# A fused attention and expert layer: the decode of a tile's experts moved behind the other tile's coefficients

### What does this kernel compute?

```python
h = silu(x_n @ W_up.T + b_up) @ W_down.T + b_down          # [tokens, 128]
q = (h @ W_q.T)                                            # 8 heads, two halves
sim = einsum('pbthn,hkpn->pbthk', q, keys)                 # 45 keys per half
scores, idx = top_k(sim, 8)                                # top keys of each half
all_scores = sx[..., :, None] + sy[..., None, :]           # 64 sums per head
sc, pk = top_k(all_scores, 8)                              # best 8 of 64
indices = all_indices[pk]                                  # ix * 45 + iy, of 2048 experts
z = silu(einsum('btd,bthkd->bthk', h, down_embed[indices]) * softmax(sc))
out = einsum('bthk,bthkd->btd', z, up_embed[indices])
```

### Which lines change?

In every turn that has tiles A, B and Ct (B being tile 1 to 29), `decoded_behind` is true. In these turns VectorE does the numbers of the best sums, the decode and the gates of the slots after `coef_parts` and `attended`; both norms come ahead of `best_keys`; `hot_T` comes last, after `searches` and `residual`. ScalarE's `expert_exp(B)` goes between the second and third coefficient copies. GpSimd takes `rest(B)` (zll) behind the best sums of Fw, and starts zl after the next turn's `columns`. TensorE takes the slots' transposes in the middle of the output matmuls. `repeat_top` is not touched. The turn with B as tile 1 decoded behind the coefficients before too, but ahead of `attended`.

```diff
+        NUMBERS_AHEAD, KEYS_AHEAD, PICKED_AHEAD = 30, 30, 30
+
+        def decoded_behind(A, B, Ct):
+
+            return bool(A and B and Ct) and B.t < PICKED_AHEAD
...
@@ GpSimd
-                if B and B.t > 0:
+                late = decoded_behind(A, B, Ct)
+                if B and B.t > 0 and not late:
                     B.wait("rh_ok")
                     rest(B, side)
...
+                    if late:
+                        Fw.wait("best_v")
+                        B.wait("rh_ok")
+                        rest(B, side)
+                        B.wait("hotc")
...
@@ ScalarE
-                if A and B and Ct and Ct.t > 0:
+                if A and B and Ct and B.t >= KEYS_AHEAD:
                     expert_exp(B)
...
-                if Ct and Ct.t == 0:
-                    expert_exp(B)
...
                     coef_copy(1)
+                if A and B and Ct and B.t < KEYS_AHEAD:
+                    expert_exp(B)
+                if Ct:
                     coef_copy(2)
...
@@ VectorE
-                if B and late_numbers(B) and Ct.t > 0:
-                    best_numbers(B)
-                    decode(B)
+                late = decoded_behind(A, B, Ct)
+                if B and late_numbers(B):
+                    if B.t >= NUMBERS_AHEAD:
+                        best_numbers(B)
+                    if B.t >= KEYS_AHEAD:
+                        decode_keys(B)
+                    if B.t >= PICKED_AHEAD:
+                        decode_picked(B)
...
                     coef_parts(1)
                     coef_parts(2)
-                if Ct and Ct.t == 0:
-                    best_numbers(B)
-                    decode(B)
+                if A:
+                    attended()
+                if late:
+                    if B.t < NUMBERS_AHEAD:
+                        best_numbers(B)
+                    if B.t < KEYS_AHEAD:
+                        decode_keys(B)
+                    decode_picked(B)
                     gates_of_slots()
-                if A:
-                    attended()
...
-                if Fw and Ct:
+                if Fw and Ct and not late:
                     best_keys()
-                if A and B and Ct.t > 0:
+                if A and B and not late:
                     gates_of_slots()
                 if L:
                     statistics()
-                if A and B and Ct.t > 0:
+                if A and B and not late:
                     hot_T(0)
                     hot_T(1)
                 if A:
                     statistics2()
                 if L:
                     norm()
-                if A and Fw:
+                if A and Fw and not late:
                     best_sums(range(RH // 2))
                 if A:
                     norm2()
+                if late:
+                    best_keys()
                 if Fw:
-                    best_sums(range(RH // 2 if A else 0, RH))
+                    best_sums(range(RH // 2 if A and not late else 0, RH))
                     searches()
-                if Ct and Ct.t == 0:
-                    hot_T(0)
-                    hot_T(1)
...
                     residual(Ct, cs)
+                if late:
+                    hot_T(0)
+                    hot_T(1)
@@ TensorE
-                if A and B:
+                if A and B and not decoded_behind(A, B, Ct):
                     slots_T()
...
                     for c in range(C):
+                        if c == C // 2 and decoded_behind(A, B, Ct):
+                            slots_T()
```

More of the change, by code:

```diff
@@ L994, in turn @@
                         hot_T(0)
+                    coef_parts(0)
+                    if B and B.last:
                         hot_T(1)
-                    coef_parts(0)
                     coef_parts(1)
                     coef_parts(2)
-                if Ct and Ct.t == 0:
-                    best_numbers(B)
-                    decode(B)
-                    gates_of_slots()
                 if A:
                     attended()
+                if late:
[4 more added lines that the diff above has]
+                    decode_picked(B)
+                    gates_of_slots()
                 if A and not Fw:
```

### What did one profiled run look like?

How to read it: one execution, slowest core, us unless ns; L and a number is a source line. 1 busy time by engine, 2 the same in 40 slices (tenths; PEclk the granted TensorE clock), 3 DMA queues, 4 the chain that set the end, 5 groups by cost and what they waited for, 6 DMA issues and landing times.

```text
span 1152.9 us, 48103 instructions
## 1 busy us (share of the span) xinstructions
PE 1110.2 (96%) x19196; PEld 997.2 (86%) x19196; DVE 992.9 (86%) x4244; ACT 756.0 (66%) x2582; POOL 331.0 (29%) x151
## 2 busy tenths in 40 slices
PE   6887999999999999999999999999999999999878
PEld 4777989898988899998989898989989888999867
DVE  3589988889888988988889988899898889998884
ACT  4774776666876666777666677666677766667411
POOL 4132133323223323223322322332322332321220
PEclk9998999999999999999999999999999999999989
DMA  9153665664466564456466456556545657544682
GB/s 210 36 134 97 160 160 101 147 154 119 124 160 127 121 160 126 126 145 160 96 152 149 123 125 160 130 118 159 132 124 141 160 89 158 147 123 119 154 191 46
DMA packets 304949, 154.54 MB, mean 134 GB/s; under 512 B 282735, under 2 KB 295895, under 8 KB 296535
## 3 DMA queue, kind: packets, MB, share of 16 engines
q1 hardware_dynamic: 304727, 151.47, 54.8%
HBM read 79.62 MB, written 4.72 MB: 73 GB/s over the span
## 4 chain that ended last, share of the span: by engine, by line
PE 89%; DVE 4%; DMA 2%; issue 2%; SPq 1%; ACT 1%; POOL 0%; DVEq 0%
PE bank L1393 19%; PE bank L1115 13%; PE bank L1094 13%; PE bank L1128 9%; PE bank L1161 9%; PE bank L1250 5%; PE bank L1169 3%; PE bank L1229 3%; PE bank L1213 3%; PE bank L1149 2%; PE bank L1187 2%; PE bank L1240 2%; PE bank L1264 2%; PE bank L1226 1%; PE bank L1268 1%
## 5 line engine op out<-in xcount | busy, mean ns | idle before, releaser
L1393 PE MATMUL bank<-ue,coef 128*128 128x256 f32 x1024 | 233.2, 382 | 1.4 <-ACT coef L449 1.4
L1393 PEld LDWEIGHTS bank<-ue,coef 128*128 128x128 f32 x1024 | 191.2, 192 | 25.4 <-ACT coef L449 1.6
L376 POOL TENSOR_TENSOR zll<-zl 128x2048 bf16<-128x2048 f32 x32 | 115.3, 3602 | 246.1 <-DVE r_h L846 246.0
L386 POOL TENSOR_TENSOR rstd<-veps,minus_half 128x1 f32<-128x1 f32 x32 | 66.1, 2067 | 411.8 <-DVE veps L868 411.8
L1094 PEld LDWEIGHTS bank<-z,hot_rT 128*128 128x128 bf16 x1984 | 150.2, 96 | 23.3 <-issue 22.3
L1115 PEld LDWEIGHTS bank<-uc,hot_r 128*128 128x128 bf16 x5952 | 152.7, 96 | 13.8 <-issue 10.1
L1115 PE MATMUL bank<-uc,hot_r 128*128 128x32 bf16 x5952 | 155.8, 177 | 8.6 <-issue 7.8
L487 ACT ACTIVATE P<-bank,smax 128x64 f32<-128x64 f32 x512 | 152.3, 350 | 8.5 <-DVE smax L737 4.7
L1094 PE MATMUL bank<-z,hot_rT 128*128 128x32 bf16 x1984 | 156.5, 177 | 0.8 <-DVE picked L709 0.8
L1094 PE MATMUL bank<-zll,hot_rT 128*128 128x32 bf16 x1984 | 155.6, 176 | 0.3 <-issue 0.3
L1094 PE MATMUL bank<-zl,hot_rT 128*128 128x32 bf16 x1984 | 155.6, 176 | 0.0
(11 more groups left out here) (162 smaller groups left out, 2164.8 us busy)
## 6 DMA issues: line engine op xcount, KB each, us to landing
hot_rT<-expert_rows SPq DMA_DIRECT2D x62, 1024.0 KB, 6.2
xt<-in_x SPq DMA_DIRECT2D x32, 128.0 KB, 2.5
out<-x1k SPq DMA_DIRECT2D x32, 128.0 KB, 2.1
ct<-in_ctx SPq DMA_DIRECT2D x32, 64.0 KB, 2.2
ue<-in_L_ffn_up_embed SPq DMA_DIRECT2D x1, 2048.0 KB, 13.7
z<-in_L_ffn_W_up SPq DMA_DIRECT2D x1, 1024.0 KB, 8.2
expert_rows<-r_h SPq DMA_DIRECT2D x64, 8.0 KB, 1.8
WupT<-expert_rows SPq DMA_DIRECT2D x1, 1024.0 KB, 4.7
```

Source lines behind the costliest of these rows:

```text
L376: nc.gpsimd.tensor_tensor(zll[:, zs, :, :], zl[:, zs, :, :], top_half(zl[:, zs, :, :]), ALU.subtract).then_inc(S["zll_ok"], 1)
L386: nc.gpsimd.tensor_tensor(rstd[:, :], veps[:, :], minus_half[:, :], ALU.pow).then_inc(S["rstd_ok"], 1)
L1393: last = mm(bG0[:, 0:DM], coef[:, c, :, :].rearrange("r h q -> r (h q)"), ue[:, c, :], start=(c == 0), stop=(c == C - 1))
```

### How fast was the old version?

| what | before |
|---|---|
| median of three runs | 1160.2 us |
| the profiled execution, its span | 1154.66 us, 1152.9 us |
| PE busy, share of the span | 1110.2 us, 96% |
| DVE busy | 992.9 us, 86% |
| ACT busy | 756.0 us, 66% |
| POOL busy | 331.0 us, 29% |
| chain that ended last | PE 89%, DVE 4% |
| one steady turn, 534 to 568 us: PE, DVE, ACT, POOL busy | 34.00, 30.55, 23.86, 10.22 us |

### What was predicted before the run?

TensorE was taken to set the pace before; after the change, a loop through VectorE and ScalarE makes it wait each turn. 1160 + 70 (some 28 turns times 2.5 us) - 4 = 1226 us, range 1195 to 1248.

### Faster or slower?

New time over old: 1.0786, so slower.

The changed kernel took 1248.26 us (median of four runs, 1243.72 to 1256.02) against 1158.49 us for the kernel before beside it: 1.0786 times as long, 95% interval 1.0747 to 1.0824. That is 90 us more, where 66 were forecast, and 0.3 us above the top of the range.

A forecast was written before the change was run, and what follows sets the result against it.

The forecast's parts named there:

- No gain to be had in the steady state: Steady-state turns: TensorE sets the pace at 33.9 us without a gap and keeps the same matmuls, so nothing is won.
- The comparisons of the keys end 3.6 us later after the coefficients: VectorE after coef_parts: decode adds 5.6 us, hot_rT comparisons moving behind take off 2.4, a wait adds 0.4: 3.6 us later.
- GpSimd's power ahead of the second norm: Norms side by side: VectorE waits about 0.4 us for GpSimd's 0.67 us power.
- Some 1.2 us of slack on ScalarE: ScalarE's path from the top_rep copy to the scores: slacks of 0.1, 0.61, 0.32 and 0.15 us absorb some 1.2 us.
- 2.4 to 2.5 us of wait of TensorE in each of 28 turns: Ahead of the scores: the remaining lateness becomes a TensorE wait recurring each turn, 28 times 2.5 us, 70 us.
- The sum of 1226 us: Whole kernel: 1160 us before, plus 70 us of waits, less 4 us at the start, gives 1226 us.
- a term that was named and given no time: TensorE's clock: waits could lower the granted clock, as when 24 output matmuls took 6.96 us for 5.18; upward risk only.
- 4.3 us won at the start: First turn decoding behind the coefficients: TensorE's 4.3 us wait for oT, caused by decoding before attended(), goes.

### Why was the prediction right in its mechanism and too small in size?

**The main cause.** The decode behind the coefficients makes the numbers of the top keys late, and ScalarE's copy of them stands ahead of the SiLUs and the masked keys that TensorE's scores need. So VectorE, ScalarE and the scores form a loop of 36.55 us where a turn took 33.9 at its shortest before, with TensorE busy throughout. That is 69 of the 89 us between the two profiled spans. Another 17 us come from TensorE's clock: it falls at the wait for the scores that the loop makes. Moving that copy alone to GpSimd brought the kernel from 1248.26 to 1185.19 us, and making only ScalarE late in the kernel before, by 2.84 us a turn, cost 57.5 us (1218.41 against 1160.92 us). With 1.65 us of the decode put back at the head of the turn the shortest turns took 35.25 us and the kernel 1202.45 us.

**No gain to be had in the steady state: right.** TensorE waited nearly nowhere there before (7 us from 120 to 1110 us), and its matmuls stayed.

**The comparisons of the keys end 3.6 us later after the coefficients: nearly right, it was 3.8.** From the last coefficient product to the last key comparison VectorE took 12.6 us before (548.91 to 561.47) and 16.4 us after (582.02 to 598.40). The 0.44 us that it waits for GpSimd's power ahead of the second norm is there as forecast (0.4).

**Some 1.2 us of slack on ScalarE, and 2.4 to 2.5 us of wait of TensorE in each of 28 turns: right for what the turn grows by, not for the wait.** 3.8 less 1.2 is 2.6, and the turns at full clock take 36.54 to 36.70 us, 2.66 or more above the shortest turn of before. Against the mean turn of before (34.08 us) it is 2.47, and 28 times that is 69 us where 70 were forecast. TensorE's own wait is 1.9 us in the mean; part of the rest is that the 16 score matmuls behind it take 1.26 us at full clock and took 1.03 before.

**The sum of 1226 us: too small, by a term that was named and given no time.** This is the step that failed. The prediction said only that the waits could lower TensorE's clock, and its sum has nothing for it. They did, in more than half of the turns: the granted clock fell from 1.00 to 0.50 at the wait, the 16 score matmuls took up to 2.33 us and not 1.26, and where they took 2.33 the turn took mostly 37.6 to 37.7 us and not 36.55. Since the scores lie on the loop, this delay goes through to the turn. Over the kernel the turns took 22 us more than the bare loop, of which 17 are the slower scores. The prediction could have read this price from the profile of before: it quoted 24 output matmuls that took 6.96 us for 5.18 after one wait (the starts in the trace give 7.00), and put the effect into the range, whose top of 1248 us was then 0.3 us too low. A wait that returns every turn can bring the lower clock back in many turns, and belongs in the sum. In how many it would, the profile of before doesn't show.

**4.3 us won at the start: right.** The loop's first turn begins 4.6 us earlier. It is given back in part at the end, where the kernel takes 2.5 us longer, which the prediction didn't count.

**What was not seen.** The row comparisons at the turn's end move the DMA transposes from under the output matmuls to under the gathers. In the changed kernel that cost little: TensorE's gathers paused for 0.3 us in all, and 4 us of pauses fell under the transposes elsewhere. With the copy on GpSimd it cost some 30 us: 11 pauses of up to 2.5 us, 18 us in all, and the lower clock that came with nine of them. Leaving the transposes out as well gave 1155.89 us, 0.9965 times before. That it stays mostly hidden in the changed kernel because TensorE waits for the scores anyway, and its instructions can arrive meanwhile, is argued and not tested.

### What carries over to other kernels?

When work moves on an engine that isn't the bottleneck, follow each of its results to the first reader, and on to what stands behind that reader in its engine's order: here a copy of 1.06 us that nobody needed yet held up SiLUs, keys and scores. Price a wait of TensorE that returns each turn at both clock levels, from rows at either level. And when a producer moves in the turn, its transfers move with it: ask what TensorE does while they run.

### What did the runs show of the hardware?

TensorE's granted clock went from 1.00 to 0.50 at pauses that look short: in the changed kernel at two waits of 1.64 and 0.58 us with two matmuls between, and with two gathers put ahead of the scores, behind one pause of 2.29 us. The length of the pause alone doesn't tell: with a first wait of 1.60 us (at 678.15) the scores took 1.26 us, with one of 0.74 us (at 380.02) they took 2.34 us; each had a second wait of 0.58 us behind it. So one kernel has turns of 36.55 and of 37.65 us side by side.

TensorE paused for up to 2.5 us in the middle of matmuls that wait for nobody, while DMA transposes ran; without the transposes, these pauses were gone. All eleven ended 2.2 to 2.6 us after a packet of the instruction queue started, but such packets also came in turns without a pause. Shorter pauses stand in the kernel before with no transpose in flight: four of 0.4 to 0.6 us in the coefficient products, ending 2.5 to 2.7 us after such a packet started (347.96, 654.70, 859.91 and 926.91 us); without the transposes one took 1.07 us. So such pauses go with the packets, and the transposes make them longer. A pause of 3.18 us near the end of the kernel before (1092.35) has no such packet near it; its cause stays open. The Trainium skill's page "Runtime: NRT & Kernel Launch", section "Instruction fetch mechanics", says that an engine's sequencer fetches its instructions in blocks of 16 KiB through a DMA queue of its own; the profile agrees, with 2.51 MB in 153 packets, 16.4 KB each. As the time from the packet's start to TensorE's next matmul is nearly the same with and without transposes, it would be the start of the packet that comes late beside them; that is argued, and no run separates it from another effect of the transposes.

A VectorE operation of 0.20 us took 2.13 us when GpSimd's subtraction of 128x2048 elements was already running, and ended with it. The row comparisons, begun while GpSimd was in such a subtraction, took 3.13 us for 2.48; there VectorE had the time.
